# One maximum and one exp per query tile in a fused cross-attention and mixture-of-experts kernel

## What was changed

- Scores of a tile are one run of 1,602 columns in PSUM, in four pieces (290, 512, 512, 288); one maximum and one exp cover all of them. The next tile's scores wait for the whole exp.
- The 1/sqrt(128) is folded into the product of Wq and Wk; q is evicted once, and VectorE makes its low part from PSUM.
- The three small loads (Wq, Wk, bq) are issued by ScalarE, ahead of its table load; the first eight chunks of context 0 come in two transfers.
- GpSimd takes the first normalisation of batches 2 and 3, the second one of batches 0 and 1, and the copy of the context's high part of every batch.

Lines only "..." stand for parts left out: declarations of semaphores and tensors, the waits of the first expert units (now `exped >= NT`), and the removal of `context_high` from VectorE.

```diff
...
     BANK = 512
-    SPLIT_A = 2 * BANK
-    REST = (KPAD - SPLIT_A) // 2 + (KPAD - SPLIT_A) // 2 % 2
-    SHIFT = BANK - REST
+    FIRST = (KPAD - 2 * BANK) // 2 + (KPAD - 2 * BANK) // 2 % 2
+    PIECES = ((0, FIRST), (FIRST, FIRST + BANK), (FIRST + BANK, FIRST + 2 * BANK), (FIRST + 2 * BANK, KPAD))
+    SHIFT = BANK - FIRST
     LOW_ON_DVE = (11, 12, 30, 31)
...
     LOW_AFTER = {4: 6, 5: 7, 6: 8, 8: 9, 9: 10, 10: 11}
+    LN1_POOL = (2, 3)
+    LN2_POOL = (0, 1)
     WARM = 8
...
...
                 keys = ctx[b, 0:FULL * P, :].rearrange("(p c) d -> p c d", c=FULL)
-                sp.dma_start(ctx_sb[:, b, 0:8, :], keys[:, 0:8, :]).then_inc(ctx_loaded[b][0], 16)
+                if b == 0:
+                    sp.dma_start(ctx_sb[:, b, 0:4, :], keys[:, 0:4, :]).then_inc(ctx_start, 16)
+                    sp.dma_start(ctx_sb[:, b, 4:8, :], keys[:, 4:8, :]).then_inc(ctx_loaded[b][0], 16)
+                else:
+                    sp.dma_start(ctx_sb[:, b, 0:8, :], keys[:, 0:8, :]).then_inc(ctx_loaded[b][0], 16)
                 sp.dma_start(ctx_sb[:, b, 8:FULL, :], keys[:, 8:FULL, :]).then_inc(ctx_loaded[b][1], 16)
...
             sp.dma_start(xs[:, 0], xv[:, 0]).then_inc(x0_loaded, 16)
-            sp.dma_start(wq_sb[:, :], wq).then_inc(wqk_loaded, 16)
-            sp.dma_start(wk_sb[:, :], wk).then_inc(wqk_loaded, 16)
-            sp.dma_start(bq_sb[:, :], bq.rearrange("(p o) -> p o", o=1)).then_inc(wqk_loaded, 16)
             load_ctx(0)
...
...
+            def normalise(ln, dst, tiles, rstd_sem, count, out_sem):
+                pool.wait_ge(rstd_sem, count)
+                for j in range(NJ):
+                    nc.gpsimd.tensor_scalar(dst[:, j, :], tiles[:, j, :], mean_var[:, ln, j, 0:1],
+                                            rstd[:, ln, j:j + 1], ALU.subtract, ALU.mult).then_inc(out_sem, 1)
+
+            def ln1(b):
+                rstd_of(0, var1_ready, rstd1_ready, b + 1)
+                pool.wait_ge(filled, place[("xn1T", b - 1)] + 1)
+                normalise(0, xn1, x_sb[:, NJ * b:NJ * (b + 1), :], rstd1_ready, b + 1, xn1_ready)
+
+            def ln2(b):
+                rstd_of(1, var2_ready, rstd2_ready, b + 1)
+                if b >= 1:
+                    pool.wait_ge(filled, place[("xn2T", b - 1)] + 1)
+                normalise(1, xn2, x2[:, NJ * b:NJ * (b + 1), :], rstd2_ready, b + 1, xn2_ready)
+
+            def context_high(b):
+                if b == 0:
+                    pool.wait_ge(ctx_start, 16)
+                pool.wait_ge(ctx_loaded[b][0], 16)
+                if b >= 1:
+                    pool.wait_ge(pv_done, b)
+                nc.gpsimd.tensor_copy(ctx_hi[:, :, :], ctx_sb[:, b, 0:SPLIT_C, :]).then_inc(ctx_high, 1)
+
...
...
             nc.gpsimd.memset(euler[:, :], 2.718281828459045).then_inc(pool_step, 1)
+            context_high(0)
+            context_low(0)
             rstd_of(0, var1_ready, rstd1_ready, 2)
-            rstd_of(0, var1_ready, rstd1_ready, 3)
-            context_low(0)
+            ln1(2)
             bias_x()
...
                 if b >= 2:
-                    rstd_of(1, var2_ready, rstd2_ready, b - 1)
-                if b + 2 < B:
-                    rstd_of(0, var1_ready, rstd1_ready, b + 3)
+                    ln2(b - 2)
                 for k in pieces_beside(b):
                     weight_low(k)
+                if b + 2 < B:
+                    ln1(b + 2)
+                context_high(b)
                 context_low(b)
...
...
                 take(s)
-                if b >= 1:
-                    act.wait_ge(q_split, b)
-                nc.scalar.activation(q_f[:, :], bank(s)[:, 0:S], ACT.Identity, bias=q_bias[:, 0:1], scale=SCALE)
-                nc.scalar.activation(q_hi[:, b % 2, :], bank(s)[:, 0:S], ACT.Identity, bias=q_bias[:, 0:1],
-                                     scale=SCALE).then_inc(act_took, 1)
+                nc.scalar.activation(q_hi[:, b % 2, :], bank(s)[:, 0:S], ACT.Identity,
+                                     bias=q_bias[:, 0:1]).then_inc(act_took, 1)
...
...
-            def exp_half(t, h):
-                if h == 0:
-                    act.wait_ge(max_ready, t + 1)
-                    if t >= 2:
-                        act.wait_ge(filled, place[probs_slot(t - 2, NG - 1)] + 1)
-                lo, hi = ((0, SPLIT_A), (SPLIT_A, KC))[h]
-                nc.scalar.activation(probs[:, t % 2, lo:hi], score_columns(lo, hi), ACT.Exp, bias=neg_max[:, t:t + 1],
-                                     accum_out=exp_sum[:, t, h:h + 1]).then_inc(exped, 1)
-
             def exps(t):
-                exp_half(t, 0)
-                exp_half(t, 1)
+                act.wait_ge(max_ready, t + 1)
+                if t >= 2:
+                    act.wait_ge(filled, place[probs_slot(t - 2, NG - 1)] + 1)
+                nc.scalar.activation(probs[:, t % 2, 0:KC], score_columns(0, KC), ACT.Exp, bias=neg_max[:, t:t + 1],
+                                     accum_out=exp_sum[:, t:t + 1]).then_inc(exped, 1)
...
...
+            act.dma_start(bq_sb[:, :], bq.rearrange("(p o) -> p o", o=1)).then_inc(wqk_loaded, 16)
+            act.dma_start(wq_sb[:, :], wq).then_inc(wqk_loaded, 16)
+            act.dma_start(wk_sb[:, :], wk).then_inc(wqk_loaded, 16)
             nc.scalar.preload_act_table(ACT.Exp)
...
             nc.scalar.activation(q_bias[:, :], qk[:, D:D + 1], ACT.Copy, scale=SCALE)
-            nc.scalar.activation(qk_w[:, :], qk[:, 0:D], ACT.Copy).then_inc(act_took, 1)
+            nc.scalar.activation(qk_w[:, :], qk[:, 0:D], ACT.Copy, scale=SCALE).then_inc(act_took, 1)
             def take_weights(s, dst):
...
...
             take_ctxT(1, 0)
-            exp_half(0, 0)
+            exps(0)
             take_ctxT(1, 1)
-            exp_half(0, 1)
             take_weights(("woT",), woT)
...
             take_weights(("vo_w",), vo_w)
-            exp_half(1, 0)
+            exps(1)
             take_ctxT(1, 2)
             take_ctxT(1, 3)
-            exp_half(1, 1)
             take_probsT(0, 0)
...
...
                     take_xn2T(b - 2)
-                exp_half(2 * b + 1, 0)
+                exps(2 * b + 1)
                 if b + 1 < B:
                     take_ctxT(b + 1, 3)
-                exp_half(2 * b + 1, 1)
                 if b + 1 < B and b >= 2:
...
...
-            def max_half(t, h):
-                lo, hi = ((0, SPLIT_A), (SPLIT_A, KC))[h]
-                dve.wait_ge(scored, 2 * t + h + 1)
-                nc.vector.tensor_reduce(row_max[:, t, h:h + 1], score_columns(lo, hi), AXX, ALU.max).then_inc(dve_step, 1)
-                steps[0] += 1
-                if h == 1:
-                    dve.wait_ge(dve_step, steps[0])
-                    nc.vector.tensor_reduce(neg_max[:, t:t + 1], row_max[:, t, :], AXX, ALU.max,
-                                            negate=True).then_inc(max_ready, 1)
-
             def maxima(t):
-                max_half(t, 0)
-                max_half(t, 1)
+                dve.wait_ge(scored, t + 1)
+                nc.vector.tensor_reduce(neg_max[:, t:t + 1], score_columns(0, KC), AXX, ALU.max,
+                                        negate=True).then_inc(max_ready, 1)
             def denominators(b):
-                dve.wait_ge(exped, 4 * (b + 1))
+                dve.wait_ge(exped, NJ * (b + 1))
                 t = slice(NJ * b, NJ * (b + 1))
-                then(nc.vector.tensor_tensor(denom[:, t], exp_sum[:, t, 0], exp_sum[:, t, 1], ALU.add))
-                then(nc.vector.reciprocal(rdenom[:, t], denom[:, t]))
+                then(nc.vector.reciprocal(rdenom[:, t], exp_sum[:, t]))
...
...
-            def context_high(b):
-                dve.wait_ge(ctx_loaded[b][0], 16)
-                if b >= 1:
-                    dve.wait_ge(pv_done, b)
-                nc.vector.tensor_copy(ctx_hi[:, :, :], ctx_sb[:, b, 0:SPLIT_C, :]).then_inc(ctx_high, 1)
-
             def q_low(b):
-                dve.wait_ge(act_took, takes(("q", b), "A"))
-                nc.vector.tensor_tensor(q_lo[:, b % 2, :], q_f[:, :], q_hi[:, b % 2, :].bitcast(F32),
-                                        ALU.subtract).then_inc(q_split, 1)
+                s = ("q", b)
+                dve.wait_ge(act_took, takes(s, "A"))
+                nc.vector.scalar_tensor_tensor(q_lo[:, b % 2, :], bank(s)[:, 0:S], q_bias[:, 0:1],
+                                               q_hi[:, b % 2, :].bitcast(F32), ALU.add,
+                                               ALU.subtract).then_inc(dve_took, 1)
...
...
                 dve.wait_ge(dve_took, takes(s, "D"))
+                if b - 1 in LN2_POOL:
+                    dve.wait_ge(xn2_ready, NJ * b)
                 norm_stats(1, x2[:, NJ * b:NJ * (b + 1), :], var2_ready)
...
...
                 if b == 1:
-                    max_half(2 * b, 0)
+                    maxima(2 * b)
                 for g in range(SPLIT_G):
...
                 if b >= 2:
-                    max_half(2 * b, 0)
-                max_half(2 * b, 1)
```

(65 more changed lines are left out.)

## What the kernel has to compute

```python
x = x + attention(q=layernorm(x), k=ctx, v=ctx)   # x (4, 256, 128), ctx (4, 1601, 128), one head, softmax over 1601 keys
# qp = q Wq' + bq, kp = k Wk', vp = v Wv' + bv, softmax(qp kp' / sqrt(128)) vp Wo' + bo
xf = layernorm(x)                                 # 1024 tokens
probs = softmax(xf @ router_w + router_b)         # 4 experts, the best 2 kept and renormalised
h = silu(xf @ w1[e]) * (xf @ w3[e])               # 512 wide
x = x + sum over e of gates[:, e] * (h @ w2[e])
```

## Baseline

| what | before |
|---|---|
| busy: TensorE / VectorE / ScalarE / GpSimd | 141.1 / 104.7 / 90.8 / 69.3 us |
| granted TensorE clock, mean | 0.993 |
| x of batch 0 has landed, statistics start | 2.85 us |
| normalised x of batch 0 transposed (TensorE) | 5.40 us |
| first context group transposed | 6.67 us |
| scores of tile 0, first matmul to last end | 9.20 to 11.96 us |
| scores of tile 1, first matmul to last end | 14.55 to 17.24 us |
| first context transposes of batch 2 | 26.06 us |
| last exp of the attention (tile 7) starts, second half | 66.69 us |
| statistics / rstd / normalise of one batch | 0.9 / 0.7 / 0.6 us |
| eviction of 512 columns on ScalarE, low part on VectorE | 0.60, 0.69 us |

### Profiler output for the unedited kernel

One profiled execution on the slowest core, in us unless ns is written; L12 is line 12 of the kernel. 1 busy time (PEld: TensorE's weight loads), 2 busy tenths in 40 slices (PEclk: granted clock), 3 DMA queues, 4 the chain that ended last, 5 costly groups with the idle time before them and its releaser, 6 DMA issues.

```text
span 153.0 us, 2388 instructions
## 1 busy us (share of the span) xinstructions
PE 141.1 (92%) x789; PEld 118.5 (77%) x789; DVE 104.7 (68%) x237; ACT 90.8 (59%) x187; POOL 69.3 (45%) x60
## 2 busy tenths in 40 slices
PE   7695989999999999999979999989999999999981
PEld 7564767999999889888968887856868888788861
DVE  2178979579998994953968655977663946263773
ACT  3256686989488936688324777463565365665540
POOL 2301077006914261632693555339276566556700
PEclk9999999999999999999999999999999999999997
DMA  3987910000501300130000281000006002000002
GB/s 77 293 268 272 371 57 4 0 2 2 137 4 22 115 4 0 38 99 4 0 0 0 58 310 52 0 0 0 0 4 274 2 0 73 0 0 0 0 0 69
DMA packets 7365, 10.00 MB, mean 65 GB/s; under 512 B 1173, under 2 KB 5050, under 8 KB 7098
## 3 DMA queue, kind: packets, MB, share of 16 engines
q1 hardware_dynamic: 7354, 9.86, 19.8%
HBM read 9.31 MB, written 0.54 MB: 64 GB/s over the span
## 4 chain that ended last, share of the span: by engine, by line
PE 67%; DVE 14%; issue 6%; ACT 5%; DMA 3%; POOL 2%; SPq 1%; DVEq 0%; POOLq 0%; ACTq 0%
PE scores L928 8%; PE scores L930 8%; PE scores L929 8%; PE transit L962 5%; PE acc L928 5%; PE acc L930 5%; PE acc L929 5%; PE acc L1007 4%; PE scores L982 4%; PE scores L985 3%; PE scores L983 3%; DVE row_max L632 3%; DMA ctx_sb<-in_ctx_dram 3%; DVE xn L617 2%; DVE probsT_lo L661 2%
## 5 line engine op out<-in xcount | busy, mean ns | idle before, releaser
L401 POOL TENSOR_TENSOR probsT_lo<-probs,probsT_hi 128x512 fp32r<-128x512 f32 x19 | 24.2, 1272 | 19.8 <-ACT probsT_hi L560 19.8
L928 PE MATMUL scores<-xn2T_hi,w_hi 128*128 128x512 f32 x64 | 26.2, 409 | 0.0
L929 PE MATMUL scores<-xn2T_lo,w_hi 128*128 128x512 f32 x64 | 25.3, 395 | 0.0
L930 PE MATMUL scores<-xn2T_hi,w_lo 128*128 128x512 f32 x64 | 25.3, 395 | 0.0
L846 DVE TENSOR_TENSOR probs<-scores,probs 128x512 f32<-128x512 f32 x20 | 13.8, 690 | 16.1 <-ACT probs L554 10.3
L560 ACT ACTIVATE probsT_hi<-probs 128x512 fp32r<-128x512 f32 x20 | 12.7, 634 | 19.6 <-DVE probs L846 19.6
L346 POOL TENSOR_TENSOR rstd<-var_eps,neg_half 128x2 f32<-128x2 f32 x8 | 6.1, 761 | 34.8 <-DVE var_eps L612 34.7
L554 ACT ACTIVATE probs<-scores 128x512 f32<-128x512 f32 x31 | 18.1, 587 | 1.4 <-PE scores L930 1.4
L401 POOL TENSOR_TENSOR probsT_lo<-ctx_sb,probsT_hi 128x512 fp32r<-128x512 f32 x9 | 11.7, 1296 | 11.6 <-ACT probsT_hi L560 11.6
L632 DVE TENSOR_REDUCE row_max<-scores 128x1 f32<-128x1024 f32 (+1 forms) x16 | 15.4, 984 | 2.0 <-PE scores L985 1.7
L461 ACT ACTIVATE probs<-scores,neg_max 128x1024 f32<-128x1024 f32 (+1 forms) x16 | 14.8, 932 | 2.4 <-DVE neg_max L636 2.4
(11 more groups left out here) (167 smaller groups left out, 336.8 us busy)
## 6 DMA issues: line engine op xcount, KB each, us to landing
w_raw<-in_L_ffn_w_dram SPq DMA_DIRECT2D x12, 256.0 KB, 3.6
ctx_sb<-in_ctx_dram SPq DMA_DIRECT2D x4, 512.0 KB, 6.4
ctx_sb<-gates_scratch SPq DMA_DIRECT2D x2, 1024.0 KB, 4.9
ctx_sb<-in_ctx_dram SPq DMA_DIRECT2D x4, 256.0 KB
out_dram<-x_sb SPq DMA_DIRECT2D x4, 128.0 KB, 1.9
x_sb<-in_x_dram SPq DMA_DIRECT2D x1, 384.0 KB, 4.6
ctx_sb<-in_ctx_dram SPq DMA_DIRECT2D x4, 32.5 KB
x_sb<-in_x_dram SPq DMA_DIRECT2D x1, 128.0 KB, 2.1
```

The lines of the kernel that those rows point to most:

```text
L401: nc.gpsimd.tensor_tensor(h_lo[:, n % 3, :], h_f[n % 3], h_hi[:, n % 3, :].bitcast(F32), ALU.subtract).then_inc(hl_done, 1)
L928: nc.tensor.matmul(dst, lhs_hi, rhs_hi, start=first, stop=False)
L929: nc.tensor.matmul(dst, lhs_hi, rhs_lo, start=False, stop=False)
L930: return nc.tensor.matmul(dst, lhs_lo, rhs_hi, start=False, stop=last)
```

## Timing with the edit

Change in run time: +5.0%.

The changed kernel took 163.45 us (median of four executions) against 154.75 us before in the same session: ratio 1.0503, 95% interval 1.0455 to 1.0551, 5% slower. The other three spread from 161.78 to 163.8 us. The profiled one took 163.1 us, span 161.3 us. The forecast was 156.3 us, with a range up to 157.8.

The account below looks back on a forecast made before the run. The prediction took TensorE as the bound from the context transposes of batch 1 to 60 us. It summed +2.7 − 0.6 us, less some overlap, to about +1.6 us: 156.3 us, range 154.2 to 157.8.

Parts of the forecast that it names:

- the loss term of the sum: Up to batch 2's context transposes: 2.7 us of new idle, mostly TensorE waiting for PSUM banks held by whole exp and maximum.
- the start: First scores: context leaves SyncE's queue sooner, its first transfer halved; about 1 us gained, ending near 11 us, not 12.0.
- the later tiles: After the context transposes of batch 2: no further loss counted, only 0.3 us of idle to win back from.
- The bound: From batch 1's context transposes to 60 us: TensorE bounds, idle 0.30 us of 36 from 24 us; only idle can move.
- The serial count: From the end of the first scores to batch 2's context transposes: 17.8 us, so these start at 28.8 instead of 26.06.
- The gain at the end of the attention: Near 64 us: the last tile's maximum no longer stands behind a normalisation, returning at most 0.6 us of idle.
- for overlap: In the sum: a deduction of unstated size for overlap that the serial count misses, leading to about +1.6 us.

## Looking back

### Why the prediction was wrong: right direction, losses far too small

The forecast was 156.3 us against 154.71, 1.6 us slower. Measured were 163.45 us against 154.75, with a ratio of 1.0503 (1.0455 to 1.0551), about 8 us slower. The step that failed is the loss term of the sum: the forecast let TensorE lose 2.7 us up to the context transposes of batch 2 and nothing after them, and the traces show 7.0 us there and 8.9 us by the last tile. The chain that it walked is the one that costs, but it gave the start the wrong sign and put nothing at all on the clock and the later tiles.

**Main cause.** The change makes scores, maximum and exp of a tile one unit each. Before, they came in two halves, so that a half of the next tile's scores was written while exp read the other, and short evictions slipped in between. Now the steps stand one behind another: all scores, 1.82 us of maximum on VectorE, 1.69 us of exp on ScalarE, and only then the copies, low parts and statistics on which TensorE waits. With this part alone put into the kernel before, it took 165.78 us (ratio 1.0632); the changed kernel with only this part undone took 154.43 us (0.9937). No other part of the change is needed for the loss. How it divides inside the part is less sure. With exp and scores halved again and the maximum whole, the kernel took 157.58 us (1.0141), so of the 8.8 us between the ratios 1.0503 and 0.9937 about 5.6 us came back and 3.2 us did not; but that run also moved tile 2's maximum behind the low parts of tile 1 and cut the halves at another column. Halving the maximum alone, with exp whole, gave 162.11 us, with executions from 159.55 to 163.03. (The ratios 1.0503 and 0.9937 come from two sessions, each set against the kernel before in its own.)

**The bound, right.** The forecast said that TensorE is the bound with only 0.30 us of idle from 24 to 60 us, so that new idle can't be won back. The changed kernel has 3.8 us of idle there, the delay grew from 7.0 us at the context transposes of batch 2 to 8.9 us at the last tile's probability transposes, and the span ended 8.3 us later. (The forecast let the bound begin at the context transposes of batch 1. That is too early: from 12 to 24 us TensorE of the kernel before was idle for 2.6 us.)

**The start, wrong in sign.** The forecast gave the first scores about 1 us for the context leaving SyncE's queue sooner: ended by 11 us instead of 12.0. They ended at 12.3 us. The first eight chunks of the context had indeed landed when GpSimd began to copy them at 5.96 us, where TensorE had waited for them until 6.6 us before. But the product of Wq and Wk stands ahead of their transposes on TensorE. Wk had been issued ahead of the context and landed by 4.3 us; issued by ScalarE at 1.63 us, at the same time as before, it now shares the DMA engines with about 0.8 MB of context and took 4.41 us, until 6.04 us, so that the transposes start at 6.80 us instead of 6.67. The DMA share in 4 to 6 and 6 to 8 us is 0.97 and 1.07. This agrees with the Trainium skill, DMA: Bandwidth & Descriptors, section "Issuing engines are not separate DMA queues": transfers issued by different engines run on the same 16 DMA engines and interleave. With both load changes undone, tile 0's maximum starts only 0.25 us sooner, and the kernel's ratio of 1.0428 (1.0356 to 1.05) overlaps that of the change. The 0.4 us by which the first scores end later than before have, in the main, another source, since they also end at 12.32 us in the kernel with undivided scores, maximum and exp and the weights loaded as before. The traces show it in the new division of the columns. The second piece, which needs the second group of the context, starts at 9.95 us before the change and at 9.99 us after it, where TensorE waits for that group's low part; by then the kernel before has done two matmuls of 512 columns, the changed one two of 290, and the ten that are left take 2.3 us instead of 2.0.

**The serial count, nearly right.** From the end of tile 0's scores to the context transposes of batch 2 the forecast counted 17.8 us. Where the clock stayed at full speed (the changed kernel with the small loads put back on SyncE's queue) it is 18.7 us, 12.10 to 30.78; in the changed kernel's profile it is 20.7 us, 12.35 to 33.07. Some 0.6 of the missing 0.9 us lie between the exp of tile 1 and the scores of tile 2, where 2.2 us were counted and 2.8 went by (22.66 to 25.48): tile 0's third transposes need the PSUM bank of batch 1's context, which ScalarE copies only behind the exp of tile 1 and VectorE finishes 0.7 us later. The count took the path through another bank. Another 0.2 us lie in the statistics and the normalisation ahead of tile 1's scores, 2.9 us instead of 2.7.

**The clock, missed: about 2 us.** While TensorE waits for 3.4 us ahead of the scores of tile 1, without work from 13.3 to 16.7 us, its granted clock falls from 1.00 to 0.50 (2.4 to 1.2 GHz), and the following matmuls run at half speed until 22 us: the twelve of the scores took 4.0 us, where 2.2 us were counted, one of 512 columns every 0.43 us instead of 0.23. In the kernel before the longest wait there was 1.6 us and the clock stayed at 1.00. The long gap alone does not settle it: with the loads put back the same 3.4 us were waited in the profiled execution and the clock stayed up. The forecast priced idle time as idle time only. The Trainium skill, TensorE: Matmul & The Clock Gate, Part 1, says that the clock has just these two levels and that the point at which it changes varies from execution to execution. The windows at 1.00 and 0.50 agree with the first. The second agrees with one and the same kernel (loads put back) having had spans of 159.0, 160.1 and 161.0 us at mean clocks of 0.997, 0.989 and 0.979. With 12 extra matmuls in that gap the scores of tile 1 ran at full speed in 2.2 us, but the clock fell to 0.50 behind the next gap and the kernel took 163.73 us. The low clock comes on top of the serial chain: with the loads put back and the clock at full speed the span is still 6 us longer than before the change (159.0 us against 153.0).

**The later tiles, missed: about 2 us.** The forecast had losses only ahead of batch 2. From the context transposes of batch 2 to the last tile's probability transposes the kernel before needs 40.9 us (26.06 to 66.94), the changed one 42.8 us (33.07 to 75.84). Here, too, TensorE waits for whole exps (0.7 us in two waits), and for probabilities that ScalarE has not copied yet (1.0 us in two waits). With the halves restored neither wait is there: in the same part of the work TensorE waits for 0.2 us in all. The forecast took it that a TensorE that had been busy would stay so; it was busy because the halves filled just these places.

**The gain at the end of the attention, not there.** Up to 0.6 us were forecast for the last maximum no longer standing behind a normalisation. The maximum does start right behind the scores now, but TensorE's two short waits there, 0.3 us for the normalised x and 0.3 us for the exp, became one of 0.5 us for the exp: the whole maximum and exp used up the lead. With the halves restored and the rest of the change kept, both waits are gone, and the idle of 60 to 80 us is 1.06 us instead of 1.59; so the gain needed the halves. That 85.5 us instead of 86.1 are left after the last tile's transposes begin is something else, and that it equals the forecast's 0.6 is chance: up to the expert layers nothing is won, and the saving lies almost wholly in 167 matmuls of the last experts, which took 35.5 us instead of 36.1 without any idle in either. Of the eight kernels that were profiled, the five with a whole exp all show it there, the three with halves do not; why, these runs don't show. The other parts of the change, which lighten VectorE and ScalarE, leave the kernel with the halves restored at 0.9937 of before (0.9901 to 0.9972).

**The sum.** By the spans, +7.0 us up to batch 2, +1.9 us in the later tiles, −0.6 us in the expert layers: +8.3 us. The forecast had +2.7, 0 and −0.6. Of the 4.3 us that it lacked ahead of batch 2, 1.3 us are the start (12.3 us instead of 11), 0.9 us the chain and 2.0 us the clock. It then took another 0.5 us off "for overlap"; that discount had no row behind it, and the trace gave none.

### What to carry over

Merging two instructions saves their fixed cost (here 2 us on VectorE and 2 us on ScalarE in the whole kernel), but where they are steps of one chain through several engines the halves are what lets the engines overlap; count the chain at full length before merging, and the queue behind each long instruction too. Long idle of TensorE may have to be priced twice, once as idle and once as the half clock of what follows it (here up to 2 us, and not in every execution). A small load that the first product needs belongs ahead of the large ones, though here it moved the first scores by little. And a gain read off a wait in the old trace is only a gain if the change does not fill the same wait with something longer.

### What the hardware showed that was not expected

- A gap of 3.4 us was followed by a granted clock of 0.50 for about 6 us; in the kernel with the loads put back the same gap of 3.4 us was not, and the clock stayed at 1.00. Before the change and with the halves restored it stayed at 1.00 through the attention, with gaps of up to 1.6 us. It also fell to 0.50 behind shorter gaps: 2.8 us in the kernel with only the maximum halved, 2.0 us in the one with only exp and scores halved, and behind two gaps of 1.2 and 1.4 us close together in the one with the extra matmuls. What decides stays open.
- Near the start the trace gives a granted clock of 1.00 even where matmuls take about twice as long (eight context transposes in 1.73 us in the kernel with the halves restored, 1.04 in the changed one), so there durations tell more than the clock's column. The profile of the kernel with the extra matmuls has the same slow start, and its first scores end 1.3 us later for it.
- 64 KB issued at 1.63 us beside the context's first transfers took 4.41 us, 2.2 us when issued ahead of them.
- The same 512-column matmuls of the last expert units, with TensorE never idle, took 2% less time in every kernel with an undivided exp. The cause is open.
- GpSimd normalises a 128x128 tile in 0.80 us; in the kernel before VectorE took 0.34 us for such a tile (median), but up to 1.24 us at 49.6 us, while GpSimd subtracted weights (49.48 to 50.77 us). So its dearest case fell where both engines were at work; no run here separates the two.
